# Banks of transposed head sums emptied by ScalarE, one division for each half of a batch

### What does this kernel compute?

```python
scores = jnp.einsum('bhsd,bhtd->bhst', Q, K) / jnp.sqrt(jnp.float32(D_K))   # H = 16, D_K = 8
scores = jnp.where(causal[None, None], scores, -jnp.inf)
attn = jax.nn.softmax(scores, axis=-1)
out = jnp.einsum('bhst,bhtd->bhsd', attn, V)
out = out.transpose(0, 2, 1, 3).reshape(B, S, D_MODEL)
attn_out = jnp.einsum('bsd,ed->bse', out, W_O)
...
x = _layernorm(x + attn_out)
x = _layernorm(x + ffn(x))     # top 2 of 8 experts, gelu, gates normalised over the two
```

### What does the change do?

ScalarE, not VectorE, empties the OT banks: it copies the nine columns of each head, sums included, to a new buffer `sums` in SBUF, with a semaphore count of its own. VectorE no longer takes part in the event OT. A new event HN, once for each half of a batch (512 tokens, 16 heads), has VectorE take the 64 reciprocals of each partition and make all 512 quotients in one multiplication. HN stands right ahead of T1 of the same half, in the same step; T1 on TensorE waits for it. For the last batch the HN of the first half stands in the eighth step of the last unit, and that of the second half after the last OT.

```diff
-AHEAD = {8: "T1", 9: "WO", 10: "LNM"}
+AHEAD = {7: "HN", 8: "T1", 9: "WO", 10: "LNM"}
...
-            [("T1", bt, 0)], [("T1", bt, 1)], [("WO", bt, 0)], [("WO", bt, 1)],
+            [("HN", bt, 0), ("T1", bt, 0)], [("HN", bt, 1), ("T1", bt, 1)], [("WO", bt, 0)], [("WO", bt, 1)],
...
+BY_ACT = ('OT',)
+READ_OF = {}
+for e_ in RING_OF:
+    by_act = e_[0] in BY_ACT
+    READ_OF[e_] = (by_act, 1 + sum(a == by_act for a, _ in READ_OF.values()))
+RING_EVENT = list(RING_OF)
...
+        sums = sb("sums", [P, 2, 4, H, DK + 1])
+        rden = sb("rden", [P, 2, 4, H])
...
+        def wait_read(eng, event):
+            by_act, count = READ_OF[event]
+            eng.wait_ge(ring_read_act if by_act else ring_read, count)
...
-                    pe.wait_ge(ring_read, r - RING + 1)
+                    wait_read(pe, RING_EVENT[r - RING])
...
-                        pair = c if bt == B - 1 else 1
-                        pe.wait_ge(ring_read, RING_OF[("OT", 2 * NG * (bt + 1) - 2 + pair)] + 1)
+                        pe.wait_ge(heads_ready, 2 * bt + c + 1)
...
+                elif e[0] == "OT":                                   # ScalarE
+                    n = e[1]
+                    c, g, bt = n % 2, n // 2 % NG, n // 2 // NG
+                    if bt > 0 and g == 0:
+                        act.wait_ge(heads_ready, 2 * bt - 1 + c)
+                    act.wait_ge(ring_full, r + 1)
+                    nc.scalar.copy(sums[:, c, :, g * GH:(g + 1) * GH, :],
+                                   ring[:, r % RING, :].rearrange("p (t h d) -> p t h d", t=4, h=GH)[:, :, :, 0:DK + 1]
+                                   ).then_inc(ring_read_act, 1)
...
-                elif kind == "OT":                                   # VectorE
-                    n = e[1]
-                    g, c = n // 2 % NG, n % 2
-                    view = ring[:, bank, :].rearrange("p (t h d) -> p t h d", t=4, h=GH)
-                    inv = rden[:, c, :].rearrange("p (t h) -> p t h", t=4)
-                    v.reciprocal(inv, view[:, :, :, DK]).then_inc(rden_ready, 1)
-                    ve.wait_ge(rden_ready, n + 1)
-                    read(v.tensor_tensor(attn[:, c * 4:c * 4 + 4, g * 32:(g + 1) * 32].rearrange(
-                                             "p t (h d) -> p t h d", h=GH),
-                                         view[:, :, :, 0:DK], inv.unsqueeze(3).broadcast_to([P, 4, GH, DK]),
-                                         ALU.mult))
+                elif kind == "HN":                                   # VectorE
+                    bt, c = e[1:]
+                    wait_read(ve, ("OT", 2 * NG * (bt + 1) - 2 + c))
+                    if bt > 0:
+                        wait_read(ve, ("T1", bt - 1, c))
+                    v.reciprocal(rden[:, c, :, :], sums[:, c, :, :, DK]).then_inc(rden_ready, 1)
+                    ve.wait_ge(rden_ready, 2 * bt + c + 1)
+                    v.tensor_tensor(attn[:, 4 * c:4 * c + 4, :].rearrange("p t (h d) -> p t h d", h=H),
+                                    sums[:, c, :, :, 0:DK], rden[:, c, :, :].unsqueeze(3).broadcast_to([P, 4, H, DK]),
+                                    ALU.mult).then_inc(heads_ready, 1)
```

More of the change, by code:

```diff
@@ L347, in build @@
         ot = sb("ot", [P, 2, CH])
-        rden = sb("rden", [P, 2, 4 * GH])
+        sums = sb("sums", [P, 2, 4, H, DK + 1])
+        rden = sb("rden", [P, 2, 4, H])
         mx = sb("mx", [P, 2, GH, BT])
@@ L421, in build @@
         ring_read = sem("ring_read")
+        ring_read_act = sem("ring_read_act")
+        heads_ready = sem("heads_ready")
         mx_ready = sem("mx_ready")
@@ L570, in visit @@
                     v, c = e[1:]
-                    sp.wait_ge(ring_read, RING_OF[("MT", v, c)] + 1)
+                    wait_read(sp, ("MT", v, c))
                     for par in (0, 1):
@@ L780, in visit @@
                     bt, c = e[1:]
-                    pe.wait_ge(ring_read, RING_OF[("T2", bt, c)] + 1)
+                    wait_read(pe, ("T2", bt, c))
                     for t in range(4):
@@ L793, in visit @@
                     if kind == "T1":
-                        pair = c if bt == B - 1 else 1
-                        pe.wait_ge(ring_read, RING_OF[("OT", 2 * NG * (bt + 1) - 2 + pair)] + 1)
+                        pe.wait_ge(heads_ready, 2 * bt + c + 1)
                     elif kind == "WO":
-                        pe.wait_ge(ring_read, RING_OF[("T1", bt, c)] + 1)
+                        wait_read(pe, ("T1", bt, c))
                     else:
@@ L1196, in visit @@
                 kind = e[0]
+                if kind in BY_ACT:
+                    return
                 if r is not None:
@@ L1218, in visit @@
                     if i == NA - 1:
-                        ve.wait_ge(ring_read, r + 1)
+                        wait_read(ve, e)
                         v.tensor_tensor(mx[:, unit % 2, :, BT // 2:BT], mx[:, unit % 2, :, BT // 2:BT],
@@ L1261, in visit @@
                     if kind == "RA":
-                        ve.wait_ge(ring_read, RING_OF[("LG", bt, 1)] + 1)
+                        wait_read(ve, ("LG", bt, 1))
                         link_route(v.tensor_reduce(r1[:, 0, :], logits[:, :, :], AX.X, ALU.max))
@@ L1276, in visit @@
                     elif kind == "RE":
-                        ve.wait_ge(ring_read, RING_OF[("RK", bt, 1)] + 1)
+                        wait_read(ve, ("RK", bt, 1))
                         running_sums(v, half, link_route)
@@ L1298, in visit @@
                     if kind == "LNM":
-                        ve.wait_ge(ring_read, RING_OF[("WO", bt, half)] + 1)
+                        wait_read(ve, ("WO", bt, half))
                         for t in range(4):
@@ L1438, in visit @@
                     if c == 0:
-                        pool.wait_ge(ring_read, RING_OF[("A", unit, A_HALF - 1)] + 1)
+                        wait_read(pool, ("A", unit, A_HALF - 1))
                     else:
@@ L1479, in visit @@
                     elif kind == "RE":
-                        pool.wait_ge(ring_read, RING_OF[("RK", bt, 1)] + 1)
+                        wait_read(pool, ("RK", bt, 1))
                         running_sums(pp, half, link)
```

### Where does the old version spend its time?

One profiled execution on the slowest core, in us unless ns is written; L12 is line 12 of the kernel. 1 busy time (PEld: TensorE's weight loads), 2 busy tenths in 40 slices (PEclk: granted clock), 3 DMA queues, 4 the chain that ended last, 5 costly groups with the idle time before them and its releaser, 6 DMA issues.

```text
span 742.1 us, 16777 instructions
## 1 busy us (share of the span) xinstructions
PE 650.9 (88%) x5543; PEld 348.2 (47%) x5543; DVE 585.0 (79%) x1454; ACT 439.6 (59%) x835; POOL 340.6 (46%) x659
## 2 busy tenths in 40 slices
PE   7978999999989999998899999889887888999970
PEld 3444333333434333343333333433226887999970
DVE  8978788888897988888899889899756783455485
ACT  2433666676556567664656765556673655666745
POOL 4962142242162448517145751724670367755540
PEclk9995899999999999999999999999997999999995
DMA  8894329110101012010011211100016668899955
GB/s 290 272 304 164 114 84 245 52 40 14 52 2 51 8 54 84 20 52 23 29 31 37 86 35 29 51 2 3 24 34 182 173 177 236 263 255 265 271 206 170
DMA packets 60037, 83.19 MB, mean 112 GB/s; under 512 B 9250, under 2 KB 38312, under 8 KB 59952
## 3 DMA queue, kind: packets, MB, share of 16 engines
q1 hardware_dynamic: 55632, 73.58, 33.0%
q0 software_dynamic: 4320, 8.53, 3.2%
HBM read 55.37 MB, written 26.77 MB: 111 GB/s over the span
## 4 chain that ended last, share of the span: by engine, by line
PE 53%; DVE 30%; issue 6%; DMA 3%; POOL 2%; ACT 2%; SPq 2%; ACTq 0%; POOLq 0%; DVEq 0%
DVE mx L1217 17%; PE banks L767 15%; PE banks L717 9%; PE banks L747 6%; PE banks L826 5%; PE banks L837 5%; PE banks L776 3%; PE banks L712 2%; PE banks L659 2%; ACT region L884 2%; DMA region<-pairs 1%; PE banks L674 1%; PE banks L806 1%; PE banks L783 1%; PE banks L727 1%
## 5 line engine op out<-in xcount | busy, mean ns | idle before, releaser
L1217 DVE TENSOR_REDUCE mx<-banks 128x1 f32<-128x512 f32 (+3 forms) x640 | 364.7, 631 | 42.4 <-PE banks L717 40.2
L884 ACT ACTIVATE region<-banks 128x1024 f32<-128x1024 f32 (+3 forms) x256 | 201.0, 842 | 132.4 <-PE banks L747 132.3
L717 PE MATMUL banks<-region 64*128 64x512 bf16 (+3 forms) x768 | 185.4, 336 | 12.6 <-DVE mx L1217 10.3
L747 PE MATMUL banks<-region 64*128 64x512 bf16 (+3 forms) x768 | 138.3, 336 | 8.6 <-ACT region L884 5.8
L767 PE MATMUL banks<-region 128*32 128x512 f32 (+3 forms) x1024 | 118.8, 538 | 0.1
L884 ACT ACTIVATE cs_sb<-banks 128x1024 f32<-128x1024 f32 (+2 forms) x128 | 91.7, 758 | 42.6 <-PE banks L747 42.0
L1514 POOL DMA_INDIRECT results<-region,dest x71 | 70.1, 987 | 77.1 <-DVE region L1362 69.8
L712 PE MATMUL banks<-mask_sb,half_sb 64*128 64x128 bf16 (+1 forms) x384 | 81.2, 246 | 22.4 <-DVE mx L1217 18.4
L1505 POOL TENSOR_SCALAR_AFFINE_SELECT region<-region 128x256 f32<-128x256 f32 x160 | 63.7, 406 | 80.0 <-ACT region L884 78.1
L1505 POOL TENSOR_SCALAR_AFFINE_SELECT cs_sb<-cs_sb 128x256 f32<-128x256 f32 x96 | 38.0, 407 | 125.2 <-ACT cs_sb L884 124.3
L747 PEld LDWEIGHTS banks<-region 64*128 64x128 bf16 x768 | 41.9, 94 | 107.5 <-issue 42.3
(11 more groups left out here) (203 smaller groups left out, 706.8 us busy)
## 6 DMA issues: line engine op xcount, KB each, us to landing
w1e<-in_w SPq DMA_DIRECT2D x71, 322.0 KB
region<-stack_q SPq DMA_DIRECT2D x64, 112.0 KB
region<-stack_k SPq DMA_DIRECT2D x32, 224.0 KB
region<-pairs SPq DMA_DIRECT2D x71, 66.0 KB
stack_q<-x_sb SPq DMA_DIRECT2D x8, 384.0 KB, 3.7
stack_k<-x_sb SPq DMA_DIRECT2D x8, 384.0 KB, 5.0
region<-results SPq DMA_DIRECT2D x6, 512.0 KB, 5.6
stack_q<-x_sb SPq DMA_DIRECT2D x8, 256.0 KB, 3.6
```

The lines of the kernel that those rows point to most:

```text
L717: last = mm(ring[:, bank, m * n:(m + 1) * n], qst[rows, v % NG, sb_ // 4, slot_, sb_ % 4 * P:(sb_ % 4 + 1) * P], kst[rows, v % NG, slot_, ...
L747: last = mm(score[:, slot_, par, 0:n], kst[rows, u % NG, slot_, j * P:(j + 1) * P], qst[rows, u % NG, c, slot_, s0 - c * CH:s0 - c * CH + ...
L884: nc.scalar.activation(probs[i % 6][:, :, 0:n], score[:, i % 2, :, 0:n], ACT.Exp, scale=SCALE).then_inc(exp_done, 1)
L1217: read(v.tensor_reduce(dst, src, AX.X, ALU.max, negate=True))
```

### What were the times without the change?

| what | value |
|---|---|
| median of 3 runs | 746.32 us (744.93 to 746.68) |
| span of the profiled execution | 742.1 us |
| TensorE (PE) busy | 650.9 us, 88% |
| PE weight loads (PEld) busy | 348.2 us, 47% |
| VectorE (DVE) busy | 585.0 us, 79% |
| ScalarE (ACT) busy | 439.6 us, 59% |
| GpSimd (POOL) busy | 340.6 us, 46% |
| chain that ended last, by engine | PE 53%, DVE 30%, issue 6%, DMA 3%, POOL 2%, ACT 2% |

### What did the forecast say?

The prediction took TensorE and VectorE, coupled by a ring of three banks, to bound the attention together. From 746.3 us, 5.9 gained, 3.0 lost at T1 and 0.7 at the end gave about 744.1 us, range 738.5 to 750.

### What happened to the run time?

Slower: a run takes 2.4% more time than it did.

The kernel with the change takes 764.64 us (median of 4 runs, 763.91 to 768.36), 1.024 times the time before (95% interval 1.018 to 1.03): 18 us slower, where 2 us faster was forecast.

The account below looks back on a forecast made before the run.

Parts of the forecast that it names:

- What VectorE is rid of: Attention: 32 reciprocal-multiplication pairs, 17.9 us, leave VectorE; half of some 26 on the path, 13 x 0.45 = 5.9 us gained.
- The wait of T1: Between batches: TensorE stops for six HN behind VectorE's backlog, partly hidden by value products; 0.5 us each, 3 us lost.
- The length of the division: HN on VectorE: 0.70 us for a 512-wide operation plus a reciprocal of about 0.3, 1.0 us each, 8 us in all.
- The end: After the last batch: the copy and the longer division lie on the chain, about 0.3 + 0.4 us lost.
- The way to a slower end: Batch changes: every HN costs its full 1.0 us plus a drained ring, some 2 us; slower by over 0.3% had chance 0.30.
- its worst case: Whole kernel: 746.3 + 12 - 1.5 + 0.7, about 757.5 us, with the relief of the banks taken up to 1.5 us.
- its 749 for half of that: Whole kernel: the slower end was called nearer 749 us with half of the full HN and drained-ring cost.
- The sum: Whole kernel: 746.3 - 5.9 + 3.0 + 0.7, about 744.1 us; faster by over 0.3% had chance 0.43.

### Why was the prediction wrong?

The main cause of the 18 us: TensorE's transposes of the divided heads (T1) wait for the division of half a batch (HN), 1.26 us that VectorE does right in front of them, behind its queue of maxima. TensorE stopped for 1.49 and 2.33 us at each of three batch changes and for 1.78 us after the last batch, 13.2 us in all, and the clock was lowered behind the second stop of each change. Such work and such a wait, put into the kernel before with nothing moved to ScalarE, brought it from 745.2 to 763.4 us; the same division moved away from T1 brought the changed kernel from 764.6 to 752.2 us.

- **What VectorE is rid of: right in size, wrong in worth.** The 32 divisions taken away were 17.6 us of work, near the 17.9 counted, though with the longer HN added VectorE's whole busy time fell by 4.0 us and not by some 10. The prediction had 13 of the 32 divisions on the path at 0.45 us each, 5.9 us gained, because the chain of waits ran through them. An ordinary unit took 28.32 us before and 28.33 after, with 1.04 us less VectorE work: the next maximum started at the same moment, since TensorE's next bank became ready just as the division had ended. VectorE's idle time in front of it grew from 0.43 to 0.97 us. With no division at all the kernel took 744.0 us, a ratio of 0.998 (0.994 to 1.002). This step failed: in place of 5.9 us no gain was measured, and the interval leaves room for 4.3 at most.

- **The wait of T1: named, and sized far too small.** The prediction took 0.5 us for each of six, 3 us, on the ground that part hides behind the value products. This step failed too, and by more: the six stops measured 11.5 us, and with the lowered clock the attention after the first batch grew by 15.0 us (4.4, 5.8 and 5.8 us in the three batch changes, less 1.1 us in the last two units). Nothing hid: at the first half VectorE got the step's last bank 0.1 us after TensorE had begun the value products, and their 0.64 us went by while it took that maximum; at the second half four maxima of 0.6 us each ended 1.0 us after the products. Then came the whole division. Cut to 1 reciprocal and 8 columns in the same place it left stops of 0.57 and 1.41 us: 0.92 us of each stop went with the division's length, the rest is VectorE's queue, the 0.35 us of the short division and the hand-over.

- **The length of the division.** The prediction had 1.0 us, with 0.3 for 64 reciprocals from the 0.27 us of 16. The reciprocal took 0.54 and the whole 1.26 us. The 0.70 us for the multiplication held (0.69).

- **The clock, not in the sum.** Behind the second stop of each batch change the granted clock fell: it was 0.70 and then 0.61 for 4.7 us in the first (a mix of the levels of 2.4 and 1.2 GHz) and 0.50, the lower level, for 3 us in the second; before the change it was 1.00 in the same steps. The kernel before fell to the lower level too, later in each change (0.51 from 219 to 222 us). Over the attention after the first batch it stood there for 20.5 us, with the change for 34.1 and with the short division for 20.5 again. The run with the short division won 10.1 us in the attention against the change, while its six stops are only 6 x 0.92 = 5.5 us shorter. The lowered clock is the likeliest part of the other 4.6 us, though it was not measured by itself: in the last two units the kernel before had 3.4 us at the lower level, the changed one none, and took 1.1 us longer; at that price 13.6 us are about 4.4, an estimate. The page TensorE: Matmul & The Clock Gate of the Trainium skill, in its part on the HAM clock gate, says that the default state is the throttled one and activity releases it. In the first batch change the traces agree, with 0.61 behind stops of 1.49 and 2.33 us and 1.00 behind stops of 0.57 and 1.41; in the second change the clock fell to 0.50 behind the shorter stops as well.

- **The end.** 0.3 + 0.4 us was forecast for the copy and the longer division after the last batch, 0.9 measured. At the start of the expert stage the profiled execution lost another 2.4 us, for which the prediction had no term; there the granted clock was 0.70 and 0.63 for 10 us, against 1.00 before. The kernel before had its lower clock earlier (0.52 from 561 to 571 us), where its chain of waits ran mostly through VectorE's layer norm. Three kernels had the clock at 0.50 at the start of the expert stage, and each lost 2.3 to 2.5 us there: the changed one, the one with the short division and the kernel before with HN-sized work added. With the division moved away from T1 and with no division the clock was 1.00 there and nothing was lost. What makes the clock fall there in some of them is open.

- **The way to a slower end.** The prediction's sentence on it named the right mechanism, an HN at full cost with a drained ring, at 2 us each; the six together cost 15 us, 2.5 us each with the clock. It was taken for the less likely case though the order of events decides it: the division stood directly in front of the operation that waits for it. Even its worst case, 757.5 us, lay 7 us under the 764.6 measured, and its 749 for half of that does not come out of its own terms, which give about 751.5 (746.3 + 6 - 1.5 + 0.7).

- **The sum.** The 5.9 us that were not gained, the 12.0 that the waits and the clock cost beyond their 3, the 0.2 at the end and the 2.4 in the expert stage make 20.5 us, the distance from 744.1 to 764.6 us. That it comes out so exactly is chance: the two profiled executions differ by another 1.8 us in small pieces.

Moving the division is not yet a gain. Away from T1 it still left the kernel 0.9% slower than before (0.6 to 1.2%): 1.26 us in one piece between two maxima held a bank back from TensorE, twice for each batch. TensorE waited 1.14 and 1.40 us for it, where it had waited 0.24 and 0.23, and lost 0.9 and 1.2 us, 6.2 us at the three batch changes. The 16 reciprocals and 128 quotients of one bank had fitted into VectorE's idle time.

### What carries over to other kernels?

An operation on the chain of waits is worth its length only if nothing else would have ended at the same moment: before counting it, find when the next input of its engine's next operation is ready. Small pieces that fit between two hand-overs can be free where one large piece of less total work is not, above all if the large piece stands directly in front of its consumer on an engine that walks in order. Put a combined step at least one step of the pipeline ahead of what waits for it, and add to the consumer's wait the queue that the producer has to empty first. Even there one large piece can hold up the next hand-over, here by 2.1 us for each batch.

### What did the hardware show that was not expected?

The reciprocal of VectorE grows much faster with its width than a multiplication. It took 0.258 us for 16 columns and 0.543 for 64, which is 5.9 ns for each further one; the multiplication took 0.291 us for 128 columns and 0.692 for 512, 1.04 ns for each. The narrow ones read a PSUM bank and the wide ones a buffer in SBUF; a division cut to one reciprocal and 8 products, both from SBUF, took 0.154 and 0.167 us, which gives 6.2 and 1.04 ns up to the wide ones, so it is the width that counts. The page VectorE: DVE Perf Modes of the Trainium skill (section "Walkthrough: the 8-slice pipeline in each mode") says that the reciprocal is an iterated division with a repeat count of 8; the ratio of 5.7 points the same way.
